# The first batch's front of the second feed-forward placed beside the last sixteen scan states

### What is the reference?

```python
x = x + _L0_xattn_ref(ctx_1024, _layernorm(x), ...)
x = x + _L0_ffn_ref(_layernorm(x), ...)
x = x + _L1_xattn_ref(ctx_1024, _layernorm(x), ...)
x = x + _L1_ffn_ref(_layernorm(x), ...)

# the mixer: d_inner 512, 16 states, the recurrence runs over 512 positions
dA = exp(d_t[..., None] * A)
state = state * dA + (d_t * u_t)[..., None] * B_t[:, None, :]
y_t = einsum('ben,bn->be', state, C_t)
y = (y + D * u) * silu(z)            # z is the layernorm of x

# the second feed-forward
shared = silu_and_mul(x @ shared_gate_up_w.T) @ shared_down_w.T    # inner width 1408
shared = shared * sigmoid(x @ shared_gate_w.T)
router_logits = x @ gate_w.T         # 8 experts, the best 2 of each row, inner width 352
```

### Which lines change?

The code of the front moves, with the same operations for each batch, into a class `Fronts`, whose semaphores live through both stages. The scan stage issues batch 0's front: the four gathers, one a state, on GpSimd from state 46 of the last 64 (`GATHER`; the last group is states 48 to 63), then two pieces a state on every engine from state 49 (`FRONT`); pieces 30 to 39 come behind the last state. Each engine issues a state's pieces behind its own part of that state. For batch 0 the turned rows of both halves of the tiles use one PSUM bank (5) in place of two (4 and 5, as 4 sums up the states), and its buffers lie in `W` and other parts of `work`. The gathers of batch 1 are pieces 8 to 11 of batch 0's front, so they move as well. The shared expert's gate and up weights are asked for when GpSimd's last product and VectorE's product of state 55 are done, the down weights behind the last product. `stage_ffn1` starts with the shared products. Beside this, an unused way of adding states in pairs is taken out of `scan_stage`, without effect on what is issued; the signal by which SP told GpSimd that the cleared rows were written becomes a direct wait, and the four semaphores of `u1` become one.

```diff
+        class Fronts:
...
+            PIECES = 40
+            NL = E + 1
+            WIDE = ((0, 2), (2, 6), (6, FS // P))
...
+                slots = [W[:, 512 * i:512 * (i + 1)] for i in range(12)]
+                self.rows = [slots[0:4], [wk(16 + q) for q in range(4)]]
+                self.v = [slots[4:8], [wk(8 + j) for j in range(NJ)]]
+                self.zth = [slots[8:12], [wk(2 + j) for j in range(NJ)]]
+                self.xn = [[wk(16), wk(17)], [wk(0), wk(1)]]
+                xTb = [work[:, 12 * 512:16 * 512]] + [Y[:, 4 * b:4 * b + 4, :].rearrange("p t l -> p (t l)") for b in range(B - 1)]
+                self.xTb = [a.rearrange("p (c l) -> p c l", c=DK) for a in xTb]
+                self.VT, self.XT, self.LG = [[bank[5], bank[5]], [bank[4], bank[5]]], bank[6], bank[7]
...
+            def gate_up(self, sp):
+                src = self.w["shared_gate_up"].rearrange("(c p) f -> p c f", p=P)
+                for c, (lo, hi) in enumerate(self.WIDE):
+                    for o in (0, FS):
+                        sp.dma_start(sgu[:, :, o + lo * P:o + hi * P], src[:, :, o + lo * P:o + hi * P]).then_inc(self.w_in[c], 16)
+            def down(self, sp):
+                sp.dma_start(sdw, self.w["shared_down"].rearrange("(c p) n -> p c n", p=P)).then_inc(self.dw_in, 16)
+            def keep(self, sp, t):
+                sp.wait_ge(self.C["xn_done"], t + 1)
+                sp.dma_start(xn_d[t], self.xn[t >= NJ][t % 2]).then_inc(self.xn_out[t % 2], 16)
+            def gather(self, pool, t):
+                if t == 2 * NJ:
+                    pool.wait_ge(self.C["xtr_done"], NJ)
+                    for q in range(2):
+                        pool.wait_ge(self.xn_out[q], 32)
+                at_least(pool, self.C["x_done"], t - 3)
+                nc.gpsimd.indirect_dma_start(
+                    out=self.ys_b(t), out_offset=None, in_=ys_d[0][:, :],
+                    in_offset=bass.IndirectOffsetOnAxis(ap=slot[:, 0, t:t + 1].bitcast(U32), axis=0)).then_inc(self.ga_in[t % 4], 16)
...
+            def gpsimd(self, pool, b, p):
+                t0 = b * NJ
+                if b < B - 1 and 8 <= p < 8 + NJ:
+                    self.gather(pool, t0 + NJ + p - 8)
+                if p == 7:
+                    pool.wait_ge(self.C["mean_done"], t0 + NJ)
+                    nc.gpsimd.tensor_tensor(ve, mvz[:, :, 1], powers[:, 0:1].broadcast_to([P, NJ]), ALU.add).then_inc(self.C["root_done"], 1)
+                    pool.wait_ge(self.C["root_done"], 3 * b + 1)
+                    nc.gpsimd.tensor_tensor(ve, ve, powers[:, 1:2].broadcast_to([P, NJ]), ALU.pow).then_inc(self.C["root_done"], 1)
+                    pool.wait_ge(self.C["root_done"], 3 * b + 2)
+                    nc.gpsimd.tensor_tensor(rzh, ve, powers[:, 2:3].broadcast_to([P, NJ]), ALU.mult).then_inc(self.C["root_done"], 1)
+                for r in range(NJ):
+                    if p == 17 + 2 * r:
+                        t = t0 + r
+                        pool.wait_ge(self.C["mean2_done"], t + 1)
+                        nc.gpsimd.tensor_tensor(ve2[:, r:r + 1], mvr[:, r, 1:2], powers[:, 0:1], ALU.add).then_inc(self.C["rstd_done"], 1)
+                        pool.wait_ge(self.C["rstd_done"], 2 * t + 1)
+                        nc.gpsimd.tensor_tensor(rstd[:, t, 0:1], ve2[:, r:r + 1], powers[:, 1:2], ALU.pow).then_inc(self.C["rstd_done"], 1)
+            def vector(self, dve, b, p):
+                t0 = b * NJ
+                for r in range(NJ):
+                    t = t0 + r
+                    X_t = X[:, t, :]
+                    if p == r + 1:
+                        dve.wait_ge(self.ga_in[t % 4], (t // 4 + 1) * 16)
+                        nc.vector.tensor_tensor(X_t, X_t, self.ys_b(t), ALU.add).then_inc(self.C["x_done"], 1)
+                    if p == r + 2:
+                        dve.wait_ge(self.C["x_done"], t + 1)
+                        self.stats[r] = self.mine(nc.vector.bn_stats(bst[:, r, :], X_t))
+                    if p == r + 3:
+                        dve.wait_ge(self.C["own_done"], self.stats[r])
+                        nc.vector.bn_aggr(mvz[:, r, :], bst[:, r, :]).then_inc(self.C["mean_done"], 1)
+                    if p == 8 + r // 2:
+                        dve.wait_ge(self.C["root_done"], 3 * b + 3)
+                        nc.vector.tensor_scalar(self.v[b > 0][r], X_t, mvz[:, r, 0:1], rzh[:, r:r + 1], ALU.subtract, ALU.mult).then_inc(self.C["z_done"], 1)
+                    if p == 11 + r // 2:
+                        dve.wait_ge(self.C["tanh_done"], t + 1)
+                        nc.vector.scalar_tensor_tensor(self.v[b > 0][r], self.zth[b > 0][r], 1.0, self.v[b > 0][r], ALU.add, ALU.mult).then_inc(self.C["silu_done"], 1)
+                    if p == 15 + 2 * r:
+                        dve.wait_ge(self.C["vt_done"], t + 1)
+                        gated = self.VT[b > 0][r % 2][:, :].rearrange("p (j s) -> p j s", j=NJ)
+                        dve.wait_ge(self.C["own_done"], self.mine(
+                            nc.vector.tensor_tensor(gated, gated, Y[:, t0:t0 + NJ, r * P:(r + 1) * P], ALU.mult)))
+                        nc.vector.tensor_tensor(X_t, X_t, self.VT[b > 0][r % 2][:, :], ALU.add).then_inc(self.C["x2_done"], 1)
+                    if p == 16 + 2 * r:
+                        dve.wait_ge(self.C["x2_done"], t + 1)
+                        self.stats[r] = self.mine(nc.vector.bn_stats(bst[:, r, :], X_t))
+                    if p == 17 + 2 * r:
+                        dve.wait_ge(self.C["own_done"], self.stats[r])
+                        nc.vector.bn_aggr(mvr[:, r, :], bst[:, r, :]).then_inc(self.C["mean2_done"], 1)
+                    if p == 19 + 2 * r:
+                        dve.wait_ge(self.C["rstd_done"], 2 * t + 2)
+                        at_least(dve, self.C["xtr_done"], t - 1)
+                        if t >= 2:
+                            dve.wait_ge(self.xn_out[t % 2], t // 2 * 16)
+                        nc.vector.tensor_scalar(self.xn[b > 0][t % 2], X_t, mvr[:, r, 0:1], rstd[:, t, 0:1], ALU.subtract, ALU.mult).then_inc(self.C["xn_done"], 1)
+                if p == 30:
+                    dve.wait_ge(self.C["lg_done"], t0 + NJ)
+                    nc.vector.tensor_copy(lg[:, t0:t0 + NJ, :], self.LG[:, t0 * self.NL:(t0 + NJ) * self.NL].rearrange("p (t e) -> p t e", t=NJ)).then_inc(self.C["lg_read"], 1)
+                if p == 33:
+                    dve.wait_ge(self.C["half_done"], b + 1)
+                    nc.vector.tensor_scalar(wgt[:, 2, t0:t0 + NJ], wgt[:, 2, t0:t0 + NJ], 0.5, 0.5, ALU.mult, ALU.add).then_inc(self.C["sig_done"], 1)
+            def scalar(self, act, b, p):
+                t0 = b * NJ
+                for r in range(NJ):
+                    t = t0 + r
+                    if p == 9 + r // 2:
+                        act.wait_ge(self.C["z_done"], t + 1)
+                        nc.scalar.activation(self.zth[b > 0][r], self.v[b > 0][r], ACT.Tanh).then_inc(self.C["tanh_done"], 1)
+                    if p == 21 + 2 * r:
+                        act.wait_ge(self.C["xtr_done"], t + 1)
+                        nc.scalar.copy(self.xTb[b][:, :, r * P:(r + 1) * P], self.XT[:, :].rearrange("p (c l) -> p c l", c=DK)).then_inc(self.C["xT_done"], 1)
+                if p == 31:
+                    act.wait_ge(self.C["lg_read"], b + 1)
+                    nc.scalar.activation(wgt[:, 2, t0:t0 + NJ], lg[:, t0:t0 + NJ, E], ACT.Tanh, scale=0.5).then_inc(self.C["half_done"], 1)
+            def tensor(self, pe, b, p):
+                t0 = b * NJ
+                for r in range(NJ):
+                    t = t0 + r
+                    if p == 14 + 2 * r:
+                        pe.wait_ge(self.C["silu_done"], t0 + NJ)
+                        at_least(pe, self.C["x2_done"], t - 1 if b else t)
+                        for j in range(NJ):
+                            last = nc.tensor.transpose(self.VT[b > 0][r % 2][:, j * P:(j + 1) * P], self.v[b > 0][j][:, r * P:(r + 1) * P], ident[:, :])
+                        last.then_inc(self.C["vt_done"], 1)
+                    if p == 20 + 2 * r:
+                        pe.wait_ge(self.C["xn_done"], t + 1)
+                        at_least(pe, self.C["xT_done"], t)
+                        for c in range(DK):
+                            last = nc.tensor.transpose(self.XT[:, c * P:(c + 1) * P], self.xn[b > 0][t % 2][:, c * P:(c + 1) * P], ident[:, :])
+                        last.then_inc(self.C["xtr_done"], 1)
+                    if p == 22 + 2 * r:
+                        pe.wait_ge(self.C["xT_done"], t + 1)
+                        if t == 0:
+                            pe.wait_ge(self.r_in, 16)
+                        for c in range(DK):
+                            last = nc.tensor.matmul(self.LG[:, t * self.NL:(t + 1) * self.NL], self.xTb[b][:, c, r * P:(r + 1) * P],
+                                                    rw[:, c * self.NL:(c + 1) * self.NL], start=c == 0, stop=c == DK - 1)
```

(180 more changed lines are left out.)

115 lines of the change are left out of this document (14 added, 101 removed).

### What did one profiled run look like?

One profiled execution on the slowest core, in us unless ns is written; L12 is line 12 of the kernel. 1 busy time (PEld: TensorE's weight loads), 2 busy tenths in 40 slices (PEclk: granted clock), 3 DMA queues, 4 the chain that ended last, 5 costly groups with the idle time before them and its releaser, 6 DMA issues. The chain is left out here.

```text
span 2218.0 us, 20008 instructions
## 1 busy us (share of the span) xinstructions
PE 1891.8 (85%) x5807; PEld 941.3 (42%) x5807; DVE 1382.2 (62%) x1893; ACT 859.7 (39%) x1388; POOL 993.6 (45%) x879
## 2 busy tenths in 40 slices
PE   8846778779688676799999963999999999999997
PEld 2212233334233443455555532555455555555553
DVE  6799998899889886798889887564211111011100
ACT  5746554546465445456565641110011111111111
POOL 0057766676667647566666664110741110111111
PEclk9978799899899689899999965899999999999998
DMA  5099300301302104767868705212656665666554
GB/s 195 29 307 198 152 10 10 152 14 47 127 39 101 70 24 171 286 238 269 326 230 331 274 29 197 74 57 87 235 163 175 182 177 172 171 188 177 175 155 150
DMA packets 102630, 341.71 MB, mean 154 GB/s; under 512 B 16944, under 2 KB 17968, under 8 KB 84480
## 3 DMA queue, kind: packets, MB, share of 16 engines
q1 hardware_dynamic: 89008, 312.09, 41.1%
q0 software_dynamic: 13520, 28.40, 5.8%
HBM read 276.53 MB, written 65.74 MB: 154 GB/s over the span
## 5 line engine op out<-in xcount | busy, mean ns | idle before, releaser
L630 POOL TENSOR_TENSOR work<-work,big 128x512 f32<-128x512 f32 x512 | 652.6, 1278 | 336.4 <-DVE bank L686 335.1
L686 DVE TENSOR_TENSOR_SCAN bank<-bank,work 128x512 f32<-128x512 f32 x512 | 624.5, 1220 | 92.4 <-ACT bank L588 63.6
L588 ACT ACTIVATE bank<-work,An 128x512 f32<-128x512 f32 x512 | 347.4, 690 | 297.0 <-DVE work L663 295.4
L529 PE MATMUL bank<-work,ident 128*128 128x512 f32 x512 | 302.7, 696 | 136.4 <-DVE work L663 111.0
L663 DVE TENSOR_TENSOR work<-bank,big 128x512 f32<-128x512 f32 x512 | 343.7, 671 | 4.4 <-PE bank L529 3.4
L1783 PE MATMUL bank<-Y,big 128*128 128x512 f32 x528 | 257.9, 592 | 0.0
L510 PE MATMUL bank<-ident,work 128*128 128x128 f32 x1024 | 177.1, 308 | 87.9 <-DVE work L663 87.8
L1621 POOL DMA_INDIRECT out_rows<-Y,meta x39 | 61.3, 1572 | 376.1 <-ACT Y L1293 260.2
L1316 DVE SCALAR_TENSOR_TENSOR work<-work,bank 128x352 f32<-128x352 f32 (+1 forms) x62 | 35.9, 579 | 307.2 <-ACT work L1306 307.2
L529 PEld LDWEIGHTS bank<-work,ident 128*128 128x128 f32 x512 | 93.8, 212 | 309.4 <-DVE work L663 233.1
L510 PEld LDWEIGHTS bank<-ident,work 128*128 128x128 f32 x1024 | 135.1, 157 | 190.6 <-DVE work L663 146.2
(11 more groups left out here) (256 smaller groups left out, 2405.1 us busy)
## 6 DMA issues: line engine op xcount, KB each, us to landing
big<-bc_d SPq DMA_DIRECT2D x64, 1024.0 KB, 6.7
work<-gate SPq DMA_DIRECT2D x39, 704.0 KB, 4.3
work<-up SPq DMA_DIRECT2D x39, 704.0 KB, 4.1
W<-gate SPq DMA_DIRECT2D x23, 1024.0 KB, 4.9
W<-up SPq DMA_DIRECT2D x23, 1024.0 KB, 4.9
W<-down SPq DMA_DIRECT2D x23, 1024.0 KB, 5.3
work<-down SPq DMA_DIRECT2D x39, 512.0 KB, 3.8
work<-xs_d SPq DMA_DIRECT2D x62, 256.0 KB, 4.9
```

Source lines behind the costliest of these rows:

```text
L529: nc.tensor.matmul(YS[:, :], ident[:, :], hC[ring(g * NS + u[0])], start=v == 0, stop=v == len(units[g]) - 1).then_inc(sum_done, 1)
L588: nc.scalar.activation(H[i % 4][:, :], delta[g % 2], ACT.Exp, scale=An[vb // B][:, g % NJ, i:i + 1]).then_inc(dA_done, 1)
L630: nc.gpsimd.tensor_tensor(dBu[i % 2], du[g % 2], Bb[:, i, :], ALU.mult).then_inc(dBu_done, 1)
L686: nc.vector.tensor_tensor_scan(H[i % 4][:, :], H[i % 4][:, :], dBu[i % 2], 0.0, ALU.mult, ALU.add).then_inc(scan_done, 1)
```

### What were the times without the change?

| | |
|---|---|
| time of the kernel, median of 3 | 2214.89 us (2213.84 to 2217.46) |
| time of the profiled execution | 2219.78 us, its span 2218.0 us |
| TensorE busy | 1891.8 us, 85% of the span |
| VectorE busy | 1382.2 us, 62% |
| ScalarE busy | 859.7 us, 39% |
| GpSimd busy | 993.6 us, 45% |
| scan of one state, VectorE L686 | 1220 ns, x512 |
| product of one state, VectorE L663 | 671 ns, x512 |
| exp of one state, ScalarE L588 | 690 ns, x512 |
| product of one state, GpSimd L630 | 1278 ns, x512 |
| shares of the chain that ended last, TensorE | L1783 10%, L1797 7%, L1271 5%, L1260 4%, L1250 4% |

### What was expected?

It saw nothing throughput-bound at first sight: last states at VectorE's pace, TensorE nearly always busy from the shared products on. State 49's delay, the states, end and barrier put the first product 7 us later: 2221 us, range 2205 to 2232.

### Faster or slower?

The edit cost 0.60% of the run time.

The changed kernel takes 2229.67 us (median of 15 runs, 2225.74 to 2235.30), the kernel before 2215.74 us (2209.17 to 2225.74): a ratio of 1.0060, interval 1.0049 to 1.0071, which is 13.3 us slower (13.9 by the two medians). The profiled execution took 2226.57 us, its span is 2224.4 us.

What follows compares the result with a forecast made beforehand.

Steps and rivals of the forecast that it cites:

- a first product 7 us later: Start of the shared products: near 1402 us, where the kernel before had 1395.66.
- Without any wait the products would start 18 us earlier; the waits take it back: Scan 49 to first shared product: without any wait products start near 1377, 18 us earlier; waits expected to take that back.
- State 49 starts 2.5 us late: Ahead of state 49's scan, at about 1325 in the old order: a start 2.5 us late.
- States 49 to 55 take 23 us: States 49 to 55, with the first front pieces beside them: 23 us in all.
- some 6 us of loss by GpSimd up to state 54: GpSimd up to state 54: gathers and square root stand between its products, about 6 us lost.
- States 56 to 59 take 22 us, 5.2 to 6.1 each: States 56 to 59: VectorE waits for TensorE's adding and half-clock turn, then 1.4 us own work; 5.2 to 6.1 us each.
- States 60 to 62 take 6.9 us each by a loop through four engines: States 60 to 62: sum 0.85, logits 1.73, turn 1.13, copy 0.59, exp 0.69, scan and product 1.72; 6.9 us each.
- the forecast's two ways to the other side: Last states: engines overlap better, or TensorE's clock rises, halving turns and logits; products near 1384, time 2203 us; faster 0.26.
- Logits, sum, copies and barrier 7 us: Behind state 63: last logits, sum and copies 5 us, the barrier 2 us.
- The weights end no wait: Ahead of the shared products: weights asked for over 10 us ahead, so they end no wait.
- The rest moves with the first product: From the first shared product on: TensorE is full, so the rest moves with it.
- The sum: State 49 to first shared product: all stages summed up give a first product near 1402, 7 us later than before.

### Why the prediction had the direction right and the loss too small

The forecast was 2221 us, some 5 us over the 2215.74 us measured before, by a first product 7 us later. Measured were 2229.67 us and, in the trace, a first product 12.7 us later.

**The main cause.** Each engine works in order, so a piece of the front that stands behind an engine's part of a state holds up the next state until its own inputs are there. The scan of state 63 came 72.2 us after that of state 49, where it had been 24.6: 47.6 us more. Of these, 21.9 are waits that VectorE did not have before and 25.7 its own work on the front, which it does one instruction after another wherever it stands: about 20.8 by the lone durations, and 4.9 because GpSimd held instructions up. What the move removed behind the last state was 37.5 us (46.15 to 8.63), and the gathers beside states 46 to 49 put 2.6 us more ahead: 47.6 + 2.6 - 37.5 = 12.7 us. So the front was moved to where VectorE was already busy all the time (24.63 of 24.63 us), its own work cost there what it cost before, and the new waits and the hold-ups came on top. With all else as in the change and the 40 pieces behind the last state, the kernel took 2213.84 us, 15.8 us below the change and the same as before (ratio 0.9994, 0.9979 to 1.0010). By the traces, each further part of the front beside the states costs about 5 us: against before, the stretch up to the first product is 3.3 us shorter with all pieces behind, 1.7 us longer with pieces 0 to 13 beside the states, 7.6 us with pieces 0 to 21 (both with the weights asked for behind the stores), and 12.7 us in the change with 0 to 29. The measured times of the two kernels with 0 to 13 and 0 to 21, four runs each, were some 5 to 10 us longer than that, which stays unexplained.

**Point by point.** What the forecast said is put first.

- *Without any wait the products would start 18 us earlier; the waits take it back.* So it was: 12.7 us of wait for ScalarE's exp, 6.0 for TensorE's turns, 3.6 for GpSimd (0.6 of it just ahead of state 49), where the old states had none.
- *State 49 starts 2.5 us late.* 2.6 us.
- *States 49 to 55 take 23 us.* This is the step that missed: they took 30.5, in every run that had these pieces beside the states. Of the 7.5 us, about 4.9 are VectorE instructions that were held up while GpSimd worked. Between states this is new, since the front was alone before; the forecast took the durations of the lone front. Without the hold-ups VectorE's 27.2 us of work would be 22.3, so the forecast's 23 left 0.7 us for waits, although it had named some 6 us of loss by GpSimd up to state 54, of which 2.5 lie ahead of state 49. Measured were 3.3 us, nearly all of it one wait, of 3.0 us: GpSimd's square root waited for VectorE's statistics, its product for state 53 stood behind the root, and the scan of state 53 waited for that product:

```profile
1337.64 0.20 POOL L1360 TENSOR_TENSOR small<-mvz,powers 128x4 f32<-128x4 f32 x1 [7.45 <-DVE mvz L1386]
1339.20 1.27 POOL L606 TENSOR_TENSOR work<-work,big 128x512 f32<-128x512 f32 x1
1340.57 1.23 DVE L655 TENSOR_TENSOR_SCAN bank<-bank,work 128x512 f32<-128x512 f32 x1 [3.01 <-POOL work L606]
```

  A hold-up looks like this, a group of four normalisations (3.74 us, where the lone front took 1.94) with the issue of a gather and a product of GpSimd in it:

```profile
1341.96 0.96 POOL L1350 DMA_INDIRECT W<-ys_d,slot  x1 [0.30 <-issue]
1342.30 3.74 DVE L1389 TENSOR_SCALAR W<-X,mvz,small 128x512 f32<-128x512 f32 x4
1342.93 1.28 POOL L606 TENSOR_TENSOR work<-work,big 128x512 f32<-128x512 f32 x1
```

- *States 56 to 59 take 22 us, 5.2 to 6.1 each.* 21.7; VectorE waits in each while TensorE adds a state and turns a tile.
- *States 60 to 62 take 6.9 us each by a loop through four engines.* 6.7 each. The scan waits for an exp, which stands behind a copy, which waits for a turn, which stands behind logits and a sum, which waits for the product of the state before. With TensorE kept busy by useless products the granted clock there was 0.86 for 0.50, these states took 5.6 us each, and the kernel took 2219.89 us, some 9 us less than the change. Neither of the forecast's two ways to the other side happened: the engines did not overlap better than the loop says, and the clock did not rise by itself with the new work, it stayed at 0.50. And where it was made to rise the time was still 0.2% above before (1.0004 to 1.0036), not under 2205 us.
- *Logits, sum, copies and barrier 7 us.* 6.9, which is 8.63 less the 1.7 of state 63.
- *The weights end no wait.* In the change so it was: TensorE's first product follows the barrier at once. SP asked for them at 1385.75, 18.7 us ahead of that product. In SP's order they also stand behind the four small stores of the normalised rows, and these landed in 2.0 us. But that no engine waits hangs on this order. With pieces 22 to 39 moved behind the last state and the weights still asked for first, the stores of the normalised rows stood behind 8.6 MB of weights, VectorE waited 19.4 us for one of them, and the kernel took 2237.41 us.
- *The rest moves with the first product.* A stretch of shared products further on started 13.2 us later, counted from the same instruction of state 43, and the time rose by 13.3 us.
- *The sum.* The forecast's stages add up to 76.5 us from 1325, a first product 5.8 us later and not 7, and its loop's terms to 6.7 us a state and not 6.9. Measured were 83.5 us in the same stages: 7.5 more in states 49 to 55, 0.5 less in the rest.

On the clock the Trainium skill ("TensorE: Matmul & The Clock Gate", section "What's actually happening") says that the throttled state is the default and activity releases it. The traces agree: in the change the granted clock was 0.50 with TensorE busy 9.2 of 30.5 us, and with the useless products 0.81 with 21.8 of 30.6 us in the same seven states.

### What carries over to other kernels?

A gap between two stages is not filled by its length but by the engine that sets the pace of the stage that takes the work: look up that engine's busy share in the very stretch (here 24.63 of 24.63 us), and if it is full, count the moved work's share on it at full price. Then walk one step of the pipeline through every engine in its order and add up the loop that a moved piece closes; a consumer in the same step as its producer turns a slack of several steps into a wait in each. Give bulk loads their place in a queue behind the small stores that some engine waits for; the traces show what it saved here, 7.9 and 13.6 us, though the times of four runs each do not confirm it.

### What did the runs show of the hardware?

VectorE's instructions were held up by GpSimd's, which no sum of their lone durations shows. The normalisation L1389 on the kernel after and with the front behind the last state (ns, least, median, most):

```profile
L1389 DVE TENSOR_SCALAR W<-X,mvz,small x4: 531/615/2212, 1342.3 to 1345.5; 128x512 f32<-128x512 f32 x4
```
```profile
L1389 DVE TENSOR_SCALAR W<-X,mvz,small x4: 534/537/573, 1361.2 to 1362.6; 128x512 f32<-128x512 f32 x4
```

The same tiles and the same operation: 534 to 573 ns while GpSimd issued a gather and made no product, and 2212 ns for the one that started during the issue of a gather (to 1342.91) and went on through a product (1342.93 to 1344.21). How the time divides between the two is not shown. The half of the silu L1392 (two inputs) rose from 679 to at most 1891 ns, an addition L1380 from 676 to at most 1778 ns, both beside products. VectorE's busy time in the whole kernel was 1382.2 us before, 1388.6 in the change and 1382.9 with the front behind the last state. The statistics L1383, with one input, stayed at 665 to 694 ns, and the scans, which read a bank, at 1.21 to 1.23 us. That is the pattern that the Trainium skill describes ("SBUF — State Buffer", section "Who interferes with whom"): VectorE and GpSimd share one pair of ports, the one that comes second stands still, and of VectorE's instructions those with both inputs in SBUF are open to this, and of those with one input tensor_scalar, which the normalisation is. The added time over all such instructions in states 49 to 55, 1.1 + 1.8 + 2.0 = 4.9 us, is the difference of the groups' times in the two traces; no run took GpSimd's work away from there, so how much of the 12.7 us it is worth at the end was not tried.
